# The stage that adds the scattered rows, rewritten by pairs of tiles, with semaphore clears and weight splits moved into other stages

### What is the reference?

```python
x = x + ln(linear_attention(ln(x)))             # 16 heads of 16, output projection wo
x = x + ln(mixture_of_8(ln(x), shared, top 2))  # width 512
x = x + ln(softmax_attention(ln(x)))            # 16 query heads, 4 key heads, Wq, Wk, Wv, Wo
x = x + ln(mixture_of_8(ln(x), shared, top 2))  # width 192, shared 384

def softmax_attention(x):
    q, k, v = x @ Wq + bq, x @ Wk + bk, x @ Wv + bv
    attn = softmax(q @ k.T / 4, axis=-1)
    return (attn @ v) @ Wo + bo
```

### What was edited?

`residual` and `AttentionProjections` are replaced by one function, `gathered_residual`. It is unrolled; it loads per pair of tiles on the sync queue into four buffers; VectorE adds, lowers and updates x on pairs (512 columns an instruction); ScalarE scales y and makes the normalised tiles, which VectorE made before. The projections are fp16 with scaled weights; the bias of q and k is a matmul of its own into the same PSUM bank, and ScalarE and VectorE make the fp16 parts straight from PSUM; v is multiplied out with tokens on the partitions, by 24 matmuls of 64 columns a group, in place of a projection and transposes. The three `clear_semaphores` with their barriers go; the semaphores of ended stages are cleared by GpSimd at the start of `softmax_attention` and `routed_experts`. The splits of both wo and of the qkv weights move into the stages that use them (`StageWeights`).

```diff
-    def clear_semaphores(cls, nc):
-        nc.all_engine_barrier()
-        nc.clear_and_free_semaphores(cls.taken_semaphores)
-        nc.all_engine_barrier()
-        cls.taken_semaphores = []
+    def ended_semaphores(cls):
+        ended, cls.taken_semaphores = cls.taken_semaphores, []
+        return ended
...
+class StageWeights:
+    def sync_load(self, sp):
+        sp.dma_start(self.given[:, :, :], self.source).then_inc(self.given_in, 16)
+    def scalar_high(self, act):
+        act.wait_ge(self.given_in, 16)
+        self.nc.scalar.activation(self.high[:, :, :], self.given[:, :, :], ACT.Copy, scale=W_SCALE)\
+            .then_inc(self.high_done, 1)
+    def vector_low(self, dve):
...
+    def power(self, pool, n, first, last, minus_half):
+        pool.wait_ge(self.var_done, n + 1)
+        nc.gpsimd.tensor_tensor(self.rstd[:, at], self.var[:, at], minus_half[:, at], ALU.pow)\
+            .then_inc(self.rstd_done, 1)
+        pool.wait_ge(self.rstd_done, n + 1)
+        nc.gpsimd.tensor_tensor(self.shift[:, at], self.shift[:, at], self.rstd[:, at], ALU.mult)\
+            .then_inc(self.shift_done, 1)
...
+def gathered_residual(core, name, y_rows, qkv=None, out_dram=None):
+    PAIRS, G, HELD = T // 2, 4, 4
...
+            def _(sp):
+                for p in range(HELD):
+                    load(p)
...
+                for g in range(NG + DRAIN):
+                    for p in pairs_of(g):
+                        if p + HELD < BY_DMA:
+                            load(p + HELD)
+                    if qkv is not None and g >= 3:
+                        store(g - 3)
+                    if out_dram is not None and 1 <= g <= NG:
+                        store_out(g - 1)
...
+                def project(g):
+                    pe.wait_ge(low, 2 * g + 2)
+                    for m, width in enumerate(QKV.WIDTHS):
...
+                        nc.tensor.matmul(out, bias.rows[:, 0, cols], bias.ones[:, :], start=True, stop=False)
...
+                    ge(pe, v_kept, g)
+                    for u in range(G):
+                        for k in range(KD):
+                            for xt, wt in ((xt_high, weights.high), (xt_high, weights.low), (xt_low, weights.high)):
...
+                for g in range(NG):
+                    for p in pairs_of(g):
+                        turn(p)
+                    project(g)
...
+                for g in range(NG + DRAIN):   # ScalarE
+                    if following:
+                        keep_high(g - 3, 0)
+                        keep_high(g - 3, 1)
+                    if qkv is not None and 2 <= g < NG + 2:
+                        normalise(g - 2)
+                    if following:
+                        keep_high(g - 3, 2)
+                    if 1 <= g <= NG:
+                        scale(g - 1)
+                    if qkv is not None and 2 <= g < NG + 2:
+                        for p in pairs_of(g - 2):
+                            raise_high(p)
...
+                for g in range(NG + DRAIN):   # VectorE
+                    if g == 1 and qkv is not None:
+                        weights.vector_low(dve)
+                        bias.vector_rows(dve, core.ident)
+                    if g < NG:
+                        for p in pairs_of(g):
+                            add_first(p)
+                        for p in pairs_of(g):
+                            add_second(p)
+                    if qkv is not None and g >= 3:
+                        for m in range(3):
+                            keep_low(g - 3, m)
+                        keep_v(g - 3)
+                    if 1 <= g <= NG:
+                        for p in pairs_of(g - 1):
+                            add(p)
+                    if g < NG:
+                        for i in tiles_of(g):
+                            y_norm.count(i, core.y)
+                    if qkv is not None and 2 <= g < NG + 2:
+                        for p in pairs_of(g - 2):
+                            lower(p)
+                    if qkv is not None and 1 <= g <= NG:
+                        for i in tiles_of(g - 1):
+                            x_norm.count(i, core.x)
+                        x_norm.sums(dve, g - 1, (g - 1) * G, g * G)
+                    if g < NG:
+                        y_norm.sums(dve, g, g * G, (g + 1) * G)
...
             def _(pool):
+                nc.clear_and_free_semaphores(ended)
...
-        Phase.clear_semaphores(nc)
...
-            split_scaled(core, "w0o", [(a["L0_attn_wo"].rearrange("(k p) f -> p k f", p=P), wo_high[:, :, :],
-                                        wo_low[:, :, :])])
...
-                split_weights(core, "w2s", [(a["qkv1"][k * P:(k + 1) * P, :], high[:, k, :], low[:, k, :])
-                                            for k in range(KD)])
```

More of the change, by code:

```diff
@@ L211, in _ @@
                 pool.wait_ge(rstd_done, 1)
[L214 to L362, removed]
-                        if adding:
-                            if t == 0:
-                                dve.wait_ge(rstd_y_done, g - 1)
-                            add((g - 2) * G + t)
-                            if t >= 1:
-                                x_halves((g - 2) * G + t - 1)
-                        if following:
-                            follower.vector_tile(dve, g - LAG, (j - LAG) % 2, t)
-                    if counting:
-                        dve.wait_ge(y_stats, g * G)
-                        y_stats_of.aggregate(dve, (g - 1) * G, G, g - 1, neg_mean[:, bass.ds((g - 1) * G, G)], -0.5)
-                    if adding:
-                        x_halves((g - 2) * G + G - 1)
-                        if follower is not None:
-                            dve.wait_ge(x_stats, (g - 1) * G)
-                            x_stats_of.aggregate(dve, (g - 2) * G, G, g - 2,
-                                                 core.mean_var[:, bass.ds((g - 2) * G, G), 0], 0.5)
-                steps(dve, step)
@@ L383, with __init__, tensor_ready @@
-class BiasRows:
-    SCALE = 64.0
-    def __init__(self, ph, bias_row):
-        self.nc, self.row = ph.nc, bias_row
-        self.given = ph.sb("bias_given", [2, D])
-        self.rounded = ph.sb("bias_rounded", [2, D], F16)
-        self.second = ph.sb("bias_second", [2, D])
+class StageWeights:
+    def __init__(self, ph, source, width):
+        self.nc, self.source = ph.nc, source.rearrange("(k p) f -> p k f", p=P)
+        self.given = ph.sb("weights_given", [P, KD, width])
+        self.high = ph.sb("weights_high", [P, KD, width], F16)
+        self.low = ph.sb("weights_low", [P, KD, width], F16)
+        self.given_in, self.high_done, self.low_done = (ph.sem(f"weights_{n}") for n in ("in", "high", "low"))
+    def sync_load(self, sp):
[5 more added lines that the diff above has]
+    def vector_low(self, dve):
+        dve.wait_ge(self.high_done, 1)
+        self.nc.vector.scalar_tensor_tensor(out=self.low[:, :, :], in0=self.given[:, :, :], scalar=W_SCALE,
+                                            in1=self.high[:, :, :], op0=ALU.mult, op1=ALU.subtract)\
+            .then_inc(self.low_done, 1)
+    def tensor_ready(self, pe):
+        pe.wait_ge(self.low_done, 1)
@@ L393, in __init__ @@
+class BiasRows:
+    ONE = 64.0
+    def __init__(self, ph, bias_row, width, copies, scale):
+        self.nc, self.row, self.width, self.copies = ph.nc, bias_row, width, copies
+        self.scale = scale / self.ONE
+        self.given = ph.sb("bias_given", [2, width])
+        self.rounded = ph.sb("bias_rounded", [2, width], F16)
+        self.second = ph.sb("bias_second", [2, width])
         self.sign = ph.sb("bias_sign", [2, 1])
-        self.rows = ph.sb("bias_rows", [2, 2, D], F16)
-        self.ones = ph.sb("bias_ones", [2, P], F16)
+        self.rows = ph.sb("bias_rows", [2, copies, width], F16)
+        self.ones = ph.sb("bias_ones", [2, 512], F16)
@@ L399, in sync_load @@
     def sync_load(self, sp):
-        sp.dma_start(self.given[:, :], self.row.to_broadcast([2, D])).then_inc(self.given_in, 16)
+        sp.dma_start(self.given[:, :], self.row.to_broadcast([2, self.width])).then_inc(self.given_in, 16)
     def gpsimd_ones(self):
-        self.nc.gpsimd.memset(self.ones[:, :], self.SCALE).then_inc(self.ones_set, 1)
+        self.nc.gpsimd.memset(self.ones[:, :], self.ONE).then_inc(self.ones_set, 1)
     def scalar_round(self, act):
         act.wait_ge(self.given_in, 16)
-        self.nc.scalar.activation(self.rounded[:, :], self.given[:, :], ACT.Copy, scale=OUT_SCALE / self.SCALE)\
+        self.nc.scalar.activation(self.rounded[:, :], self.given[:, :], ACT.Copy, scale=self.scale)\
             .then_inc(self.rounded_done, 1)
@@ L413, in vector_rows @@
         dve.wait_ge(self.given_in, 16)
-        nc.vector.tensor_scalar(self.second[:, :], self.given[:, :], ident[0:2, 1:2], OUT_SCALE / self.SCALE,
+        nc.vector.tensor_scalar(self.second[:, :], self.given[:, :], ident[0:2, 1:2], self.scale,
                                 ALU.mult, ALU.mult)
```

(165 more changed lines are left out.)

231 lines of the change are left out of this document (204 added, 27 removed).

### What did one profiled run look like?

The page is one execution under the profiler, slowest core; times in us unless marked ns, Lnnn a source line. Parts: engine busy times, 40 slices in busy tenths (PEclk is TensorE's granted clock), DMA queues, the critical chain, the costliest instruction groups (busy, mean ns, idle before and its releaser), DMA issues. The chain is left out here.

```text
span 2139.9 us, 45557 instructions
## 1 busy us (share of the span) xinstructions
PE 1681.5 (79%) x14874; PEld 974.3 (46%) x14874; DVE 1499.5 (70%) x3013; ACT 1111.7 (52%) x2270; POOL 429.3 (20%) x530
## 2 busy tenths in 40 slices
PE   1897259999999963554999999999996835989950
PEld 1775249966666642330222222222223625977730
DVE  4776677754444438748999998999961857866648
ACT  1443326633333322430899998999995523644422
POOL 2000216621221223110000000000000113734433
PEclk9998659999999985775999999999998956999975
DMA  5600005522121114213011111111002201434435
GB/s 181 279 0 1 30 30 161 156 79 61 58 61 58 60 38 130 77 52 86 29 50 50 38 49 51 37 47 50 17 17 94 80 23 60 132 98 125 125 121 177
DMA packets 98652, 164.11 MB, mean 77 GB/s; under 512 B 17892, under 2 KB 71272, under 8 KB 96168
## 3 DMA queue, kind: packets, MB, share of 16 engines
q1 hardware_dynamic: 78344, 101.03, 15.7%
q0 software_dynamic: 20128, 60.71, 8.1%
HBM read 89.04 MB, written 72.37 MB: 75 GB/s over the span
## 5 line engine op out<-in xcount | busy, mean ns | idle before, releaser
L1481 DVE TENSOR_REDUCE sa_row_max<-psum 128x1 f32<-128x1024 f32 x512 | 585.4, 1213 | 47.5 <-PE psum L1322 44.5
L1458 ACT ACTIVATE sa_probs<-psum 128x512 f32<-128x512 f32 x1024 | 551.9, 600 | 52.0 <-PE psum L1390 42.0
L1322 PE MATMUL psum<-sa_k_max,sa_q_stack 48*128 48x512 f16 x1024 | 299.5, 404 | 54.9 <-DVE sa_row_max L1481 26.4
L1349 PE MATMUL psum<-sa_probs,sa_v_now 128*32 128x256 f32 (+1 forms) x3840 | 322.4, 408 | 0.1
L1390 PE MATMUL psum<-sa_q_stack,sa_k_main 49*128 49x512 f16 x1024 | 312.7, 387 | 3.1 <-ACT sa_probs L1458 1.7
L1990 PE MATMUL psum<-m0w_all,m0fx_xt_high 128*128 x568 | 193.4, 382 | 0.7 <-DVE m0fx_xt_low L1922 0.7
L1390 PEld LDWEIGHTS psum<-sa_q_stack,sa_k_main 49*128 49x128 f16 x1024 | 65.6, 94 | 235.0 <-ACT sa_probs L1458 224.0
L1349 PEld LDWEIGHTS psum<-sa_probs,sa_v_now 128*32 128x32 f32 x3840 | 75.8, 108 | 192.4 <-issue 104.8
L1208 POOL DMA_DIRECT2D o_scratch<-sa_o_sb x32 | 17.4, 544 | 642.6 <-ACT sa_o_sb L1441 642.6
L1936 DVE TENSOR_TENSOR m0fx_ht_low<-psum,m0fx_ht_high 128x512 f16<-128x512 f32 x71 | 49.1, 692 | 134.4 <-ACT m0fx_ht_high L1904 134.4
L1881 POOL DMA_INDIRECT y_rows<-m0fx_y_sb,m0fx_x_in x71 | 68.2, 960 | 274.2 <-DVE m0fx_y_sb L1943 269.6
(11 more groups left out here) (365 smaller groups left out, 3808.8 us busy)
## 6 DMA issues: line engine op xcount, KB each, us to landing
x_rows<-la_blank SPq DMA_DIRECT2D x18, 1032.0 KB, 8.6
sa_q_stack<-q_scratch SPq DMA_DIRECT2D x192, 64.0 KB, 2.4
m0fx_x_in<-x_rows SPq DMA_DIRECT2D x71, 129.0 KB, 2.1
m1fx_x_in<-x_rows SPq DMA_DIRECT2D x71, 129.0 KB, 2.2
m0fs_stage<-in_up SPq DMA_DIRECT2D x16, 512.0 KB, 4.1
m0g_got<-y_rows POOLq DMA_DIRECT2D x16, 512.0 KB, 4.9
o_scratch<-sa_o_sb POOLq DMA_DIRECT2D x32, 256.0 KB, 2.3
wo_o_in<-o_scratch SPq DMA_DIRECT2D x32, 256.0 KB, 3.6
```

The costliest lines, as they stand in the source:

```text
L1322: nc.tensor.matmul(mx_ps[m % 2][:, half * 512:(half + 1) * 512], q_stack[h][side:side + ROWS, head, qt * P:(qt + 1) * P], k_max[side:side ...
L1349: last = nc.tensor.matmul(o_ps[32 * g:32 * g + 32, cols], v_now[:, kt, kv, :], probs[(4 * step + g) % 16][:, cols], start=(kt == 0), stop= ...
L1458: nc.scalar.activation(probs[n % 16][:, :], st_ps[bank_of(h, n)][:, :], ACT.Exp, scale=0.25 / (QK_SCALE * QK_SCALE))\
L1481: nc.vector.tensor_reduce(row_max[h][:, m % QT, m // QT:m // QT + 1], mx_ps[m % 2][:, :], AX.X, ALU.max).then_inc(s["maxed"], 1)
```

### What were the times without the change?

| what | value |
|---|---|
| time, median of 3 runs | 2143.03 us (2142.91 to 2146.22) |
| the profiled execution's own time | 2141.72 us |
| its span in the trace | 2139.9 us |
| TensorE (PE) busy | 1681.5 us, 79% |
| VectorE (DVE) busy | 1499.5 us, 70% |
| ScalarE (ACT) busy | 1111.7 us, 52% |
| GpSimd (POOL) busy | 429.3 us, 20% |
| granted TensorE clock, mean over the span | 0.886 |

### What did the forecast say?

It took stages strung end to end between barriers, with VectorE pacing m0g, as the bound. 14 + 36 + 12 + 5 + 6 = 73 us saved gives 2070, set at 2074 us for new waits; 2045 to 2103 eight times in ten.

### What happened to the run time?

The kernel now needs 2.5% less time.

The changed kernel takes 2090.63 us (median of 4 runs, 2090.06 to 2091.29) where the kernel before took 2144.62 us in the runs beside it: a ratio of 0.9747, 95% interval 0.973 to 0.9764, so 54 us less. The profiled executions have spans of 2139.9 and 2089.5 us. The page's mean granted TensorE clock is 0.886 and 0.891; busy shares hardly move.

What follows compares the result with a forecast made beforehand.

Steps and rivals of the forecast that it cites:

- The gaps between stages: Last scatter to first add of m0g: 23 us to about 9, 14 saved; ahead of m1g 6 of 10.65 us go.
- The third clear: Behind the second wo: removing this semaphore clear is worth about 5 us, by the same gap as at m1g.
- The two wo splits: Both wo stages: load and split fall into time spent waiting for the first transposes, saving 3 us each.
- The body of m0g: m0g, 151 us from first add to last store: up to 53 us saved, 36 counted since some waits return.
- three rows of VectorE: In m0g: 31.4 us wait for high parts, 12.2 us normalised tiles, perhaps 5 of 22.3 us of adds.
- a guess at other instructions: In m0g: the other paired instructions save about as much as the wider adds, perhaps 5 us.
- some waits come back: In m0g: a group's new chain crosses four engines and loads ScalarE and TensorE more, so 36 of 53 us count.
- The ends of m1g: m1g: one-pair first load, one pipeline step less and half-size last store save about 6 us; groups stay alike.
- The way to the other side: m0g: TensorE at the lower clock sets the pace, 24 us a group not 13; 90 us more, near 2164 us.

### Why was the prediction right, and which step of it was wrong?

The measured 2090.63 us lie in the range given (2045 to 2103), and faster was right; the single figure, 2074 us, was 16.6 us too low. The main cause, by undoing parts: the 54 us are a sum of three parts that add up. Putting the three clears with their barriers back cost 18.1 us, putting the small weight-split stages back cost 9.4 us, and with both put back the rewritten stage alone was still 27.8 us faster than the kernel before, of which 21.5 us lie in the body of m0g.

- **The gaps between stages (right).** The prediction took the time from last scatter to first add of m0g, 23 us, down to 9; it became 6.7. Of the 10.65 us between last scatter and first load ahead of m1g it took 6 away; 7.9 went. With the clears alone put back, the time from last scatter to first load was 10.6 us at m0g and 10.2 us at m1g, against 2.8 us at both with the change. The third clear, behind the second wo, was forecast at 5 us; the gap there went from 5.65 to 0.40 us. With the clears put back the three gaps grew by 19.2 us and the kernel by 18.1 us: here such a gap was lost about one for one.
- **The two wo splits (right in sum with the third clear, wrong for the first).** The third clear and the two splits were to bring 5 and 6 us, and these stretches lost 10.2 us. The prediction let the load and the split fall into time in which the stage waits anyway. At the first wo they did not: the small stage there was worth 4.1 us, but the wo stage grew by 2.7 us. TensorE waited 2.71 us ahead of its first product, against 0.97 with the split ahead, and began at the lower clock level.
- **The body of m0g (the mis-sized step).** The prediction added up three rows of VectorE and a guess at other instructions, up to 53 us, and kept 36 of it as an estimate. From first add to the softmax's first load it was 18.4 us. This one term was 17.6 us too large; the whole forecast was off by 16.6 us. The sum assumed that what left VectorE left the time. It did not. The wait for the high parts, 31.4 us, was counted as gone because one of two ScalarE passes went, and 26 us of it stayed: VectorE waited for TensorE's products. The adds on pairs saved 1.6 us and not 5. And the 12.2 us of normalised tiles were counted as saved because they left VectorE. With them back on VectorE it worked 106.7 us in the body and not 96.7, yet m0g was 4.6 us shorter, some 2.5 us of that through TensorE's clock in the last two groups, and the kernel took 2082.88 us, 7.8 us less.
- **What set the groups.** The middle groups take 13.8 us while VectorE works 11.4. Here is the loop once, near the end of m0g, from VectorE's timeline, TensorE's, ScalarE's and VectorE's again (start, length, engine, line, work, idle before):

```profile
886.28 1.27 DVE L1143 TENSOR_TENSOR m0g_xt_low<-psum,m0g_xt_high 128x512 f16<-128x512 f32 x2
...
887.61 0.60 PE L1041 MATMUL psum<-m0g_bias_ones,m0g_bias_rows 2*128 2x512 f16 x1 [4.87 <-DVE m0g_xt_low L1143]
...
888.54 0.63 PE L1046 MATMUL psum<-m0g_xt_high,m0g_weights_low 128*128 128x512 f16 x1
...
892.99 0.60 ACT L1098 ACTIVATE m0g_part_high<-psum 128x512 f16<-128x512 f32 x1 [1.48 <-PE psum L1046]
893.48 2.06 ACT L1082 ACTIVATE m0g_xhat<-x,m0g_x_shift,rstd 128x256 f32<-128x256 f32 x4
895.45 0.57 ACT L1098 ACTIVATE m0g_part_high<-psum 64x512 f16<-64x512 f32 x1
...
896.06 0.68 DVE L1151 SCALAR_TENSOR_TENSOR m0g_part_low<-psum,m0g_part_high 64x512 f16<-64x512 f32 x1 [1.75 <-ACT m0g_part_high L1098]
...
897.04 0.69 DVE L1132 TENSOR_TENSOR x<-y,x 128x512 f32<-128x512 f32 x1
```

  TensorE gets the low parts at 887.6, after 4.87 us idle, and runs its first products at the lower level (0.63 us each; 0.38 later in the same group). Its wide products end at 894.7. ScalarE's third high part and VectorE's third low part follow, and then, by VectorE's program order, the update of x, the statistics of y and the next low parts. In the middle group that begins at 860.2 us these three pieces are 7.14, 2.04 and 4.54 us, which make up its 13.7 us: a loop through TensorE, ScalarE and VectorE, in which no engine is full. With two of the three products left out the group fell to 11.4 us, VectorE was all but full, and the stretch from first add to the softmax attention fell by 19.7 us. ScalarE's normalised tiles stand in the loop too: ScalarE makes them between its second and third high part, and VectorE idles 1.75 us there. But with the tiles back on VectorE that wait was 0.5 to 0.6 us and the middle groups still took 13.5 to 13.7 us, since more of TensorE's products ran at the lower level (7.7 us for a group's products against 7.1). That a loop of this kind would cost something stood in the prediction ("some waits come back"); its size did not.
- **Another wait inside the body, in no term of the prediction.** GpSimd's fill of v went from the gap ahead of m0g into the stage, where it held up one VectorE instruction by 3.4 us; with the fill moved to the stage's start the body took 128.2 us and not 131.8.
- **The ends of m1g (wrong, 6 us).** A first load of one pair, a pipeline step less and a smaller last store were to bring 6 us; from first load to the end it took 66.56 us against 66.09. VectorE had less to do there, 47.45 us against 51.30, but waits took the difference. The middle groups now take 6.91 us each, of which VectorE works 5.90 and waits 0.6 and 0.3 us for ScalarE's scaling; before they took 6.5 to 7.1.
- **The way to the other side.** TensorE at the lower level as the pace of m0g: the direction was right in small (the products do hold the groups up), the price was not, 13.8 us a group and not 24. The first seven products, at the lower level, took 3.2 us (887.61 to 890.81), so that all three sets would take some 10 us at that level, an estimate, and the clock rose within the group.

Left open: the softmax attention took 678.5 us against 675.7. Kernels with the same code there took 674.9 to 678.7 us, so these 2.9 us are not clear of the spread, and no cause was found.

### What carries over to other kernels?

A stage boundary costs what lies between its last and first useful instruction, and taking a clear or a small load-and-split stage out of the chain pays its gap, less the wait that the moved work causes inside: look what the next stage's first instruction will wait for, and what the moved work will run beside. Work that leaves the busiest engine is saved only if that engine's work sets the pace. When no engine is full in a steady group, follow one group around the loop and add up the pieces, not the engines: here the pieces were products, high and low parts, and the instructions that stand ahead of the next low parts. Whether the normalised tiles would cost nothing on ScalarE behind the third high part was not tried.

### What did the runs show of the hardware that was not expected?

A VectorE instruction on 2 x 320 elements took ten times its usual time beside a GpSimd fill. The changed kernel, timelines of VectorE and GpSimd:

```profile
798.06 3.76 DVE L272 TENSOR_SCALAR m0g_bias_second<-m0g_bias_given,ident 2x320 f32<-2x320 f32 x1
...
798.14 3.51 POOL L1013 MEMSET v_v_all<- 128x4096 f32 x1
```

With the fill at the start of the stage:

```profile
798.11 0.37 DVE L272 TENSOR_SCALAR m0g_bias_second<-m0g_bias_given,ident 2x320 f32<-2x320 f32 x1
...
786.45 3.50 POOL L1007 MEMSET v_v_all<- 128x4096 f32 x1
```

With the weights split ahead, where the instruction came first by itself:

```profile
804.33 0.37 DVE L297 TENSOR_SCALAR m0g_bias_second<-m0g_bias_given,ident 2x320 f32<-2x320 f32 x1
...
807.75 3.51 POOL L1038 MEMSET v_v_all<- 128x4096 f32 x1
...
809.95 0.69 DVE L1157 TENSOR_TENSOR x<-y,x 128x512 f32<-128x512 f32 x1 [0.29 <-ACT y L1097]
```

In the changed kernel the instruction ends where the fill ends (801.8 and 801.7 us), though VectorE's row starts 0.08 us ahead of GpSimd's; with the fill out of its way it lasts 0.37 us. Not every VectorE instruction is held up: the last rows show an update of x that ran beside the fill in its usual 0.69 us. The Trainium skill, page "SBUF — State Buffer", section "Who interferes with whom", says that VectorE in a two-port mode and GpSimd take a shared pair of ports as an exclusive lock, so that the later one blocks for the whole instruction; the trace agrees with the block, 3.76 against 0.37 us. It does not show in which mode the instruction ran, and by the rows' starts VectorE was the earlier of the two.
